# Five engine queues in a new order around the same instructions

**Profiler page.** How to read it: one execution, slowest core, us unless ns; L and a number is a source line. 1 busy time by engine, 2 the same in 40 slices (tenths; PEclk the granted TensorE clock), 3 DMA queues, 4 the chain that set the end, 5 groups by cost and what they waited for, 6 DMA issues and landing times.

```text
span 3098.5 us, 78637 instructions
## 1 busy us (share of the span) xinstructions
PE 3011.6 (97%) x26980; PEld 2705.9 (87%) x26980; DVE 2245.4 (72%) x4975; ACT 2427.6 (78%) x6218; POOL 1885.4 (61%) x1747
## 2 busy tenths in 40 slices
PE   6899999999999999999999999999999999999996
PEld 5788988988988988988888888888888889889885
DVE  5677777777777777777777777777777777777763
ACT  3688888788788778878878878878878888887874
POOL 3356666666666666665665665665665665666664
PEclk9999999999999999999999999999999999999998
DMA  3000010010010010100100100100100100100100
GB/s 145 25 29 27 24 34 27 24 34 27 24 34 20 30 30 20 34 30 21 34 27 24 34 27 24 34 27 24 34 27 24 34 27 24 34 27 24 34 12 15
DMA packets 101943, 93.54 MB, mean 30 GB/s; under 512 B 14736, under 2 KB 101008, under 8 KB 101776
## 3 DMA queue, kind: packets, MB, share of 16 engines
q1 hardware_dynamic: 101904, 93.00, 9.6%
HBM read 76.17 MB, written 16.78 MB: 30 GB/s over the span
## 4 chain that ended last, share of the span: by engine, by line
PE 86%; DVE 6%; issue 3%; ACT 3%; POOL 1%; DVEq 0%; DMA 0%; POOLq 0%; SPq 0%; ACTq 0%
PE ps_f L291 11%; PE ps_f L293 10%; PE ps_f L292 10%; PE ps_ao L497 8%; PE ps L291 5%; PE ps L292 5%; PE ps L293 5%; PE ps L477 4%; PE ps L487 4%; PE ps_ao L544 4%; PE ps_g L293 3%; PE ps_g L292 3%; PE ps_g L291 3%; ACT norm L701 2%; PE ps_ao L291 2%
## 5 line engine op out<-in xcount | busy, mean ns | idle before, releaser
L1046 POOL TENSOR_TENSOR hid_lo<-hid_full,hid_hi 128x512 fp32r<-128x512 f32 x512 | 692.0, 1355 | 364.5 <-ACT hid_hi L664 345.6
L1023 POOL TENSOR_TENSOR rstd<-vareps,neg_half 128x2 f32<-128x2 f32 x256 | 217.8, 851 | 612.1 <-DVE vareps L836 612.1
L291 PE MATMUL ps_f<-down_w_hi,hid_hi 128*128 128x256 f32 x2048 | 588.4, 287 | 1.2 <-POOL hid_lo L1046 1.1
L292 PE MATMUL ps_f<-down_w_lo,hid_hi 128*128 128x256 f32 x2048 | 570.5, 279 | 0.0
L293 PE MATMUL ps_f<-down_w_hi,hid_lo 128*128 128x256 f32 x2048 | 569.9, 278 | 0.0
L681 ACT ACTIVATE prob<-ps,s_least 128x256 f32<-128x256 f32 x1024 | 468.7, 488 | 6.2 <-DVE s_least L884 5.3
L291 PEld LDWEIGHTS ps_f<-down_w_hi,hid_hi 128*128 128x128 f32 x2048 | 385.5, 188 | 23.3 <-issue 19.9
L884 DVE TENSOR_REDUCE s_least<-ps 128x4 f32<-128x1024 f32 x256 | 309.8, 1210 | 120.1 <-PE ps L477 120.0
L293 PEld LDWEIGHTS ps_f<-down_w_hi,hid_lo 128*128 128x128 f32 x2048 | 388.3, 190 | 0.0
L292 PEld LDWEIGHTS ps_f<-down_w_lo,hid_hi 128*128 128x128 f32 x2048 | 385.8, 188 | 0.0
L664 ACT ACTIVATE hid_hi<-hid_full 128x512 fp32r<-128x512 f32 x512 | 323.7, 632 | 16.2
(11 more groups left out here) (161 smaller groups left out, 9572.1 us busy)
## 6 DMA issues: line engine op xcount, KB each, us to landing
adj_in<-adj_keys SPq DMA_DIRECT2D x128, 256.0 KB, 2.8
xT_in<-x_features SPq DMA_DIRECT2D x64, 256.0 KB, 2.7
norm<-x_nodes SPq DMA_DIRECT2D x64, 256.0 KB, 2.7
out_nodes<-norm SPq DMA_DIRECT2D x64, 256.0 KB, 2.1
row_vectors<-all_row_vectors SPq DMA_DIRECT2D x1, 1536.0 KB, 10.8
raw_up<-L_w_ff SPq DMA_DIRECT2D x1, 1024.0 KB, 8.6
raw_down<-L_w_ff SPq DMA_DIRECT2D x1, 1024.0 KB, 10.9
raw_v<-L_Wv SPq DMA_DIRECT2D x4, 256.0 KB, 9.7
```

Source lines behind the costliest of these rows:

```text
L291: nc.tensor.matmul(ps_out, left[0], right[0], start=first, stop=False)
L292: nc.tensor.matmul(ps_out, left[0], right[1], start=False, stop=False)
L1046: pool.tensor_tensor(hid[1][:, 2 * m:2 * m + 2, :], hid_full[:, 2 * m:2 * m + 2, :], value(hid[0][:, 2 * m:2 * m + 2, :]), ALU.subtract).t ...
```

**Starting point.**

| what | before |
|---|---|
| median time of 3 runs (lowest to highest) | 3102.17 us (3101.47 to 3102.88) |
| span of the profiled execution | 3098.5 us |
| TensorE matmul (PE) busy | 3011.6 us, 97% |
| TensorE weight load (PEld) busy | 2705.9 us, 87% |
| ScalarE (ACT) busy | 2427.6 us, 78% |
| VectorE (DVE) busy | 2245.4 us, 72% |
| GpSimd (POOL) busy | 1885.4 us, 61% |
| chain that ended last, by engine | PE 86%; DVE 6%; issue 3%; ACT 3%; POOL 1% |
| PE busy in one steady body, 1502.40 to 1549.20 us | 46.40 of 46.80 us |
| PE busy in the first 60 us | 33.92 us |
| PE busy from 3041 us to the end | 39.78 us |

**Reference program.**

```python
def _gat(h, adj, W, a, out_features):
    Wh = jnp.matmul(h, W)
    Wh1 = jnp.matmul(Wh, a[:out_features])
    Wh2 = jnp.matmul(Wh, a[out_features:])
    e = Wh1 + jnp.swapaxes(Wh2, 1, 2)
    e = jax.nn.leaky_relu(e, negative_slope=ALPHA)
    scores = jnp.where(adj > 0, e, NEG)
    att = jax.nn.softmax(scores, axis=1)
    return jnp.matmul(att, Wh)
# layer 0
h = _gat(x, adj, W1, a1, Fout)
h = _gat(h, adj, W2, a2, W2.shape[1])
h = _layernorm(residual + h, g_ln1, b_ln1)
ff = jnp.matmul(jax.nn.relu(jnp.matmul(h, w_ff1) + b_ff1), w_ff2) + b_ff2
src = _layernorm(h + ff, g_ln2, b_ln2)
# layer 1: q, k of 8 heads, 32 wide
attn = jax.nn.softmax(jnp.einsum('bhid,bhjd->bhij', q, k) / np.sqrt(dh), axis=-1)
for r in range(Wv.shape[0]):
    v_r = (src @ Wv[r] + bv[r]).reshape(Bb, Nn, h, dh).transpose(0, 2, 1, 3)
    mask = (adj_matrix == r)[:, None]
    out = out + jnp.einsum('bhij,bhjd->bhid', attn * mask, v_r)
attn_out = out.transpose(0, 2, 1, 3).reshape(Bb, Nn, Dm) @ Wo + bo
x = _ln(src + attn_out, g1, beta1)
ff = jax.nn.gelu(x @ W1 + b1, approximate=False) @ W2 + b2
return _ln(x + ff, g2, beta2)
```

**Change tried.** No instruction is added to or dropped from the work on a graph; the order in each engine's list changes, and with it the place at which one body ends and the next begins. A new flag `old` and index `f` = t-2 let norm 3 of graph t-1 end in the next body on VectorE, GpSimd, ScalarE and in the store; a body B+1 is added at the end for it, and the loop runs from 3 instead of 2. SyncE now has one body like the others, and the three loads of graph 0 stay in the setup. `pe_prob_turn(b, 1, 0)` moves ahead of the flag, the scores of the second heads stand first in the body, and the outputs of the second heads (`pe_av_all(b, 1)`) stand ahead of the first scores of the next graph.

TensorE:

```diff
-        def pe_body(pe, t, nxt, gat, ff0, att1, ff1):
-
-            a, b, c, d, e = t + 1, t, t + 2, t - 1, t + 3
+        def pe_body(pe, t, nxt, gat, ff0, att1, ff1, old):
+
+            a, b, c, d, e, f = t + 1, t, t + 2, t - 1, t + 3, t - 2
+            if att1:
+                pe_scores(pe, b, 1)
             if ff0:
                 pe_up(pe, a, 0, 1)
                 pe_up(pe, a, 0, 2)
                 pe_up(pe, a, 0, 3)
-            if att1:
-                pe_scores(pe, b, 1)
-            if ff0:
-                pe_down(pe, a, 0, 0, 0)
             if gat:
                 pe_gat_mix(pe, c, 0)
...
-            if ff1:
-                pe_turn(pe, d, 2)
-            if ff0:
-                pe_down(pe, a, 0, 0, 1)
-                pe_down(pe, a, 0, 1, 0)
-                pe_down(pe, a, 0, 1, 1)
+            if ff0:
+                pe_down(pe, a, 0, 0, 0)
             if gat:
                 pe_gat_wh1(pe, c, 1)
...
+            if ff0:
+                pe_down(pe, a, 0, 0, 1)
+            if ff1:
+                pe_turn(pe, d, 2)
+            if ff0:
+                pe_down(pe, a, 0, 1, 0)
+                pe_down(pe, a, 0, 1, 1)
             if att1:
                 pe_v(pe, b, 0)
+                pe_prob_turn(pe, b, 1, 0)
                 pe_flag(pe, b)
-                pe_prob_turn(pe, b, 1, 0)
                 pe_v(pe, b, 1)
+                pe_prob_turn(pe, b, 1, 1)
                 pe_v_more(pe, b)
-                pe_prob_turn(pe, b, 1, 1)
+            if ff1:
+                pe_up(pe, d, 1, 0)
             if ff0:
                 pe_turn(pe, a, 1)
...
             if ff1:
-                pe_up(pe, d, 1, 0)
+                pe_up(pe, d, 1, 1)
+                pe_up(pe, d, 1, 2)
             if att1:
                 pe_av_all(pe, b, 0)
                 pe_av_one(pe, b, 0)
                 pe_av_more(pe, b, 0)
-            if ff1:
-                pe_up(pe, d, 1, 1)
-                pe_up(pe, d, 1, 2)
-                pe_up(pe, d, 1, 3)
             if gat:
                 pe_gat_mix(pe, c, 1)
...
             if ff1:
+                pe_up(pe, d, 1, 3)
                 pe_down(pe, d, 1, 0, 0)
             if ff0:
                 pe_qk(pe, a)
+            if att1:
+                pe_av_all(pe, b, 1)
+                pe_av_one(pe, b, 1)
+            if ff0:
+                pe_scores(pe, a, 0)
+            if gat:
+                pe_turn(pe, c, 0)
             if ff1:
                 pe_down(pe, d, 1, 0, 1)
-            if ff0:
-                pe_scores(pe, a, 0)
-            if gat:
-                pe_turn(pe, c, 0)
-            if ff1:
-                pe_down(pe, d, 1, 1, 0)
             if nxt:
                 pe_gat_rows(pe, e)
                 pe_gat_cols(pe, e)
             if ff1:
-                pe_down(pe, d, 1, 1, 1)
+                pe_down(pe, d, 1, 1, 0)
+            if att1:
+                pe_av_more(pe, b, 1)
             if nxt:
                 pe_gat_wh1(pe, e, 0)
...
-            if att1:
-                pe_av_all(pe, b, 1)
-                pe_av_one(pe, b, 1)
-                pe_av_more(pe, b, 1)
+            if ff1:
+                pe_down(pe, d, 1, 1, 1)
             if ff0:
                 pe_prob_turn(pe, a, 0, 0)
+            if att1:
+                pe_wo(pe, b)
+            if ff0:
+                pe_prob_turn(pe, a, 0, 1)
             if gat:
                 pe_up(pe, c, 0, 0)
-            if att1:
-                pe_wo(pe, b)
-            if ff0:
-                pe_prob_turn(pe, a, 0, 1)
 
 
```

ScalarE:

```diff
-        def act_body(act, t, nxt, gat, ff0, att1, ff1):
-
-            a, b, c, d, e = t + 1, t, t + 2, t - 1, t + 3
+        def act_body(act, t, nxt, gat, ff0, att1, ff1, old):
+
+            a, b, c, d, e, f = t + 1, t, t + 2, t - 1, t + 3, t - 2
+            if att1:
+                act_prob_turned(act, b, 0, 1)
             if gat:
                 act_gat_exp(act, c, 0)
-            if att1:
-                act_prob_turned(act, b, 0, 1)
-            if ff0:
+            if ff0:
+                act_hidden(act, a, 0, 0)
                 act_hidden(act, a, 0, 1)
                 act_hidden(act, a, 0, 2)
                 act_hidden(act, a, 0, 3)
             if ff1:
                 act_norm_end(act, d, 2)
+            if att1:
+                act_prob(act, b, 1, 0)
+            if old:
+                act_norm_end(act, f, 3)
+            if ff1:
                 act_turned(act, d, 2)
-            if att1:
-                act_prob(act, b, 1, 0)
+            if gat:
+                act_gat_pre(act, c, 1)
+            if att1:
                 act_prob(act, b, 1, 1)
-            if gat:
-                act_gat_pre(act, c, 1)
+                act_prob_turned(act, b, 1, 0)
+            if ff0:
+                act_norm_end(act, a, 1)
+            if att1:
+                act_prob_turned(act, b, 1, 1)
+            if gat:
                 act_gat_wh(act, c, 1)
-            if att1:
-                act_prob_turned(act, b, 1, 0)
-            if ff0:
-                act_norm_end(act, a, 1)
+            if ff0:
                 act_turned(act, a, 1)
             if gat:
                 act_gat_exp(act, c, 1)
@@ -734,13 +755,11 @@
                     act_down_setup(act, 1)
             if ff1:
                 act_hidden(act, d, 1, 0)
-            if att1:
-                act_ao(act, b, 0)
-                act_prob_turned(act, b, 1, 1)
-            if ff1:
                 act_hidden(act, d, 1, 1)
                 act_hidden(act, d, 1, 2)
                 act_hidden(act, d, 1, 3)
+            if att1:
+                act_ao(act, b, 0)
             if ff0:
                 act_qk(act, a)
             if gat:
@@ -748,18 +767,14 @@
                 act_turned(act, c, 0)
             if ff0:
                 act_prob(act, a, 0, 0)
-                act_prob(act, a, 0, 1)
+            if att1:
+                act_ao(act, b, 1)
             if nxt:
                 act_gat_wh(act, e, 0)
                 act_gat_pre(act, e, 0)
-            if att1:
-                act_ao(act, b, 1)
-            if ff0:
+            if ff0:
+                act_prob(act, a, 0, 1)
                 act_prob_turned(act, a, 0, 0)
-            if ff1:
-                act_norm_end(act, d, 3)
-            if gat:
-                act_hidden(act, c, 0, 0)
 
 
```

VectorE, from the start of the new body to its reading of the adjacency (what is left out removes the old order or follows it):

```diff
-        def dve_body(dve, t, nxt, gat, ff0, att1, ff1):
-
-            a, b, c, d, e = t + 1, t, t + 2, t - 1, t + 3
+        def dve_body(dve, t, nxt, gat, ff0, att1, ff1, old):
+
+            a, b, c, d, e, f = t + 1, t, t + 2, t - 1, t + 3, t - 2
+            if ff1:
+                dve_mask_more(dve, d, 0)
+            if att1:
+                dve_turned(dve, b, 1)
...
+            if ff1:
+                dve_rec(dve, d, 1, 1)
+            if ff0:
+                dve_gat_split(dve, a, 1)
...
+            if gat:
+                dve_fence(dve, c)
+            if ff1:
+                dve_mask(dve, d, 1)
+            if ff0:
+                dve_norm(dve, a, 0)
+            if ff1:
+                dve_ao(dve, d, 0)
+            if att1:
+                dve_least(dve, b, 0, 0)
+            if ff1:
+                dve_mask_more(dve, d, 1)
+            if ff0:
+                dve_turned(dve, a, 0)
...
+            if att1:
+                dve_least(dve, b, 0, 1)
+            if gat:
+                dve_gat_wh12(dve, c, 0)
+            if ff1:
+                dve_ao(dve, d, 1)
+            if old:
+                dve_norm(dve, f, 3)
+            if gat:
+                dve_gat_score(dve, c, 0)
...
+            if ff1:
+                dve_norm(dve, d, 2)
+            if att1:
+                dve_adj_top(dve, b)
...
```

SyncE and the runs of bodies:

```diff
-        def sp_body(sp, t, gat, att1, ff1):
-
-            if gat:
-                sp_features(sp, t + 3)
-                sp_edges0(sp, t + 3)
-                sp_nodes(sp, t + 3)
-            if att1:
-                sp_edges1(sp, t + 1)
-                sp_reach(sp, t + 1)
-            if ff1:
-                sp_store(sp, t - 1)
-
+        def sp_body(sp, t, nxt, gat, ff0, att1, ff1, old):
+
+            a, b, c, d, e, f = t + 1, t, t + 2, t - 1, t + 3, t - 2
+            if gat:
+                sp_nodes(sp, c)
+            if att1:
+                sp_edges1(sp, b)
+                sp_reach(sp, b)
+            if nxt:
+                sp_features(sp, e)
+            if old:
+                sp_store(sp, f)
+            if nxt:
+                sp_edges0(sp, e)
+
+
+            pass
 
         def product(ps_out, left, right, first, last):
...
         def run(eng, body):
 
-            body(eng, -3, True, False, False, False, False)
-            body(eng, -2, True, True, False, False, False)
-            body(eng, -1, True, True, True, False, False)
-            body(eng, 0, True, True, True, True, False)
-            body(eng, 1, True, True, True, True, True)
-            with eng.Fori(2, B - 3) as t:
-                body(eng, t, True, True, True, True, True)
```

(188 more changed lines are left out.)

**Effect.** Slower: a run takes 1.9% more time than it did.

| | before | after |
|---|---|---|
| median time (lowest to highest) | 3102.53 us (3101.47 to 3103.49, 4 runs) | 3160.29 us (3158.31 to 3161.63, 4 runs) |
| span of the profiled execution | 3098.5 us | 3156.5 us |
| mean of 60 steady bodies | 46.80 us | 47.43 us |

The kernel became slower, ratio 1.0186 with a 95% interval of 1.0172 to 1.0200. The profiled span grew by 58.0 us. Cut where the first heads' scores of the third and of the second-last graph start, it grew by 15.8 us in the fill (173.3 to 189.1 us), by 38.0 us in the 60 bodies between (2808.0 to 2846.0 us) and by 4.1 us in the drain (117.3 to 121.4 us).

The account below looks back on a forecast made before the run. The prediction took TensorE to bound the kernel: 25 us won from its idle time gives 3077 us, 6 us back for small new waits and nothing from the ends gives 3083 us, range 3066 to 3120 us.

Parts of the forecast that it names:

- TensorE bounds the kernel, its instructions stay, and only the 0.40 us per body in which it is idle can be won: TensorE in a steady body: idle 0.40 of 46.80 us, so the change can win only that and something at the ends.
- Two waits of 0.40 us per body go, 25 us won: TensorE's waits before the first heads' outputs (0.24 us) and for norm 1's end (0.16 us) vanish in some 62 bodies.
- The scores behind ScalarE's copies still fit: Second heads' scores need two 0.593 us ScalarE copies with one 1.4 us up as cover; fits by some tenths of a us.
- New waits cost 0.1 us per body: Less slack at the second heads' scores, last up's Gelu and graph attention's exponentials brings small new waits, 6 us back in total.
- A late ScalarE is the strongest way to slower: ScalarE, 78% busy, late to the copies or ReLU: 1 us lost per body, 62 us, giving 3139 us; slower overall 0.19.
- Nothing from the ends: Fill and drain: no gain or loss expected, since their long waits belong to the dependences of single graphs.

**Why the prediction was wrong.**

The prediction was 3083 us, faster; measured were 3160.29 us, slower by 1.86%.

**TensorE bounds the kernel, its instructions stay, and only the 0.40 us per body in which it is idle can be won:** right on the bound, wrong on the size. TensorE's matmuls count the same (26980), and the steady loss is in what it waits for. But 0.40 us is the time in which no matmul was in flight. By the starts of the stages two waits alone held about 0.8 us: 1.20 us for turned probabilities that undisturbed take 0.79, and 1.86 us for an up product that behind another kind of stage takes 1.46.

**Two waits of 0.40 us per body go, 25 us won:** the direction was right and more was won, 0.56 us per body, though only one of the two went. The wait for norm 1 went (0.41 us less in the turned probabilities ahead of its transpose), the one ahead of the first heads' outputs fell by 0.15 us of about 0.4. The added cover was there, but GpSimd's rstd of norm 1 had been put behind the gain and shift of norm 2, two instructions of 1.29 us, ahead of which it stood in the kernel before. In a kernel with that rstd ahead of them again (beside the two edits below and two stages swapped on ScalarE) both waits vanished.

**The scores behind ScalarE's copies still fit:** right. The second copy ended at 1529.39 us and the scores started at 1530.05 us, so some tenths of a us were left, and the copies took 603 instead of 593 ns. The up ahead of them took 1.59 us, about 0.1 us more than before.

**New waits cost 0.1 us per body:** this is the step that failed. They cost about 1.1 us: 0.73 us at the first down product of feed-forward 1 and 0.4 us ahead of the values. With the 0.56 us won and some 0.1 us in small differences that is the 0.66 us by which the steady body grew, 38 of the 58 us. The forecast looked for lateness on ScalarE, the fullest queue beside TensorE, and took the lengths of all instructions as fixed. The main cause of the measured outcome is that the new order lays VectorE's mask (1.22 us) over GpSimd's low halves of the hidden values (1.29 us), and those two run in turns: the mask took 1.69 us on average over the kernel instead of 1.22, the second low half ended at 1511.94 us where two undisturbed ones, one behind the other, would end at 1510.4 us by estimate, and the down product waited for it in every body. Two edits that touch nothing else, the second heads' mask moved behind norm 0 on VectorE and the rstd and centre of norm 0 moved ahead of the low half of the graph's input on GpSimd, brought the body from 47.46 to 46.67 us and the time from 3160.3 to 3110.3 us, 50 of the 58 us. Both put back the order that the kernel before had. They give more than the 38 us of the steady loss, as the wait ahead of the values stays but the 0.56 us won stay too. Moving the mask alone won 3.7 us, as it then met other work of GpSimd and TensorE waited for norm 0 instead (1.69 us where 1.08 are undisturbed); moving GpSimd's rstd alone was not tried.

**A late ScalarE is the strongest way to slower:** the side was right, the engine was not. ScalarE did come late ahead of the values, as it waited for GpSimd's centre of norm 3, but with the copy of the transposed norm 2 put ahead of the end of norm 3 on ScalarE the 0.40 us won ahead of the values came back as 0.39 us of waits ahead of norm 1's transpose. The time fell by 6.6 us only, and on top of the two edits the swap changed nothing (3111.0 us with it, 3110.3 without).

**Nothing from the ends:** wrong. The fill grew by 15.8 us, the drain by 4.1 us, together 20 of the 58 us. In the body before the first attention the small q and k bias products had stood behind the down product and covered norm 1; the new order puts them ahead of it, and TensorE waited 5.0 us, 3.1 us before. Putting them back won 5.8 us, of which the fall of that wait to 3.3 us shows 1.7; how the rest comes about is not shown. The cause of the other 10 us of the fill and of the 4 us of the drain stays open, as nothing was tried on them; the trace shows more idle time of TensorE there (39 to 47 us in the fill, 24 to 27 us in the drain) and more time at the lower level of the granted clock in it (14 to 31 us and 19 to 29 us).

What is left with all of these edits (mask, norm 0's rstd, ScalarE's swap, bias products) adds up in the profiles: a body of 46.58 us wins 0.22 x 60 = 13 us, fill and drain lose 15 us, and the kernel stands at 3105.2 us beside 3101.9.

**What to carry to other kernels.**

When a change only reorders queues, write down for each long VectorE instruction that works in SBUF alone, those with two inputs there first, what GpSimd does at that moment in the new order; an overlap can add a whole instruction to one of them (1.08 to 1.16 us here), and what counts is whether somebody waits for it. The sum of such stretching says little: VectorE was busy for less after the change than before. Lengths from the trace before hold only for the overlaps of the trace before. A wait that is removed in a loop with near full engines is worth what the next wait leaves of it, so test moves together as well as alone. And read what a wait holds from the spacing of the stages' starts, not from the time in which nothing was in flight: here 0.8 us against 0.40 us per body.

**What the hardware showed that was not expected.**

Even GpSimd's smallest instructions wait until a mask has ended: rstd of 128x2 took 1.68 us instead of 0.70 to 0.75 us. Two VectorE instructions with a single SBUF tensor of full size were stretched beside GpSimd as well: the fence (integer to float, 128x512) took 1.44 us in the kernel with norm 1's rstd moved ahead on GpSimd and 0.42 us in the changed one (in the kernel before it took 1.55 us beside a low half), the high half of the attention weights (128x256) 0.70 and 0.35 us. An instruction that reads one tensor in PSUM and one in SBUF kept its length beside GpSimd: the sum of norm 1 took 0.68 us at 1495.92 while a GpSimd instruction ran from 1495.00 to 1496.28 us, and none of the 64 sums of norm 1 in that kernel took over 0.69 us. The effect of one swap in one queue can be large and against its sign: the rstd and centre of norm 1 (0.9 us) moved ahead of the gain and shift of norm 2 (2.6 us) on GpSimd removed 0.68 us of waits per body, brought 1.36 us at the k product and some 0.2 us in small differences, and took the time from 3111.0 to 3161.4 us.
